# Output stage of an attention and mixture-of-experts layer: four consecutive tokens to a partition

### What is the reference?

```python
x = L0_attn_x
xn = _layernorm(x, axis=-1)
s = _L0_attn_ref(xn, L0_attn_W_qkv, L0_attn_W_out)     # attention, then o @ W_out.T
g = _silu(_L0_ffn_ref(xn, router_w, router_b, we_gate, we_up, we_down))
x = x + s * g

# in _L0_ffn_ref, for each token:
topk_weights, topk_indices = jax.lax.top_k(router_logits, k=2)
topk_weights = jax.nn.softmax(topk_weights, axis=-1)
# output row = sum over the two chosen experts of weight * expert_row
```

### What was edited?

In `combine` a partition now holds tokens 4p to 4p+3 of a chunk. `x` and `out` then move in one contiguous piece of 8 KB a partition. The attention output is kept in DRAM by chunk, so that its four groups are also one piece of 8 KB. The matmul takes every fourth column of the attention chunk as its weights. The row numbers and weights of the tokens must follow the new order: `attend` writes `pos` and `wts` to DRAM in token order, four transfers of 512 elements of 4 bytes in each of its 16 iterations, and `experts` reads them back once, four transfers with 2,048 pieces of 16 bytes each, on the SyncE queue behind the loads of its first block.

```diff
-    attn_d = dram("attnT", (NIT, P, T), f32)
+    attn_d = dram("attnT", (NCH, P, NG, CH), f32)
+    tok_d = [dram("rows_of_tokens", (2, NTOK), i32), dram("weights_of_tokens", (2, NTOK), f32)]
...
+        pos4 = sb("pos4", [P, 2, NCH, TPC], i32)
+        wts4 = sb("wts4", [P, 2, NCH, TPC], f32)
...
 # AttentionPlan
+        put(15, 0.1, "Y", 0)
...
 # attend, SyncE
+                elif kind == "Y":
+                    for src, dst in zip((pos, wts), tok_d):
+                        for m in range(2):
+                            sp.dma_start(dst[m:m + 1, bass.ds(it * CH, CH)].rearrange("o (t p) -> p (o t)", p=P),
+                                         src[:, m, bass.ds(it * TPC, TPC)], allow_slow_non_contiguous=True)\
+                              .then_inc(tok_out, 16)
                 elif kind == "U":
...
-                    sp.dma_start(attn_d[bass.ds(it, 1), :, n * CH:(n + 1) * CH].rearrange("o p t -> (o p) t"),
-                                 ot[:, n % 2, :]).then_inc(ot_out[n % 2], 16)
+                    sp.dma_start(attn_d[bass.ds((it // NG) * CPB + n, 1), :, bass.ds(it % NG, 1), :]
+                                 .rearrange("o p g t -> (o p) (g t)"), ot[:, n % 2, :]).then_inc(ot_out[n % 2], 16)
...
+            sp.wait_ge(tok_out, NIT * 4 * 16)
...
 # experts, SyncE
             load_rows(0, 0)
+            for kept, src in zip((pos4, wts4), tok_d):
+                for m in range(2):
+                    sp.dma_start(kept[:, m, :, :], src[m:m + 1, :].rearrange("o (c p t) -> (o p) c t", p=P, t=TPC))\
+                      .then_inc(tok_in, 16)
             with sp.Fori(0, NBLK // 2) as i:
...
+            sp.wait_ge(tok_in, 4 * 16 + UP)
...
 # combine
-                    batch, at_t = c // CPB, (c % CPB) * CH
-                    sp.dma_start(at[n][:, :, :], attn_d[bass.ds(batch * NG, NG), :, bass.ds(at_t, CH)]
-                                 .rearrange("g p t -> p g t")).then_inc(in_[n], 16)
-                    sp.dma_start(xr[n][:, :, :], x[bass.ds(c * CH, CH), :].rearrange("(t p) d -> p t d", p=P))\
+                    sp.dma_start(at[n][:, :, :], attn_d[bass.ds(c, 1), :, :, :]
+                                 .rearrange("o p g t -> (o p) g t")).then_inc(in_[n], 16)
+                    sp.dma_start(xr[n][:, :, :], x[bass.ds(c * CH, CH), :].rearrange("(p t) d -> p t d", p=P))\
                       .then_inc(in_[n], 16)
...
-                    nc.gpsimd.tensor_copy(ix[n][:, :, :], pos[:, :, bass.ds(c * TPC, TPC)]).then_inc(idx, 1)
+                    nc.gpsimd.tensor_copy(ix[n][:, :, :],
+                                          pos4[:, :, bass.ds(c, 1), :].rearrange("p m o t -> p m (o t)")).then_inc(idx, 1)
...
-                    nc.vector.tensor_copy(wt[n][:, :, :], wts[:, :, bass.ds(c * TPC, TPC)]).then_inc(wt_cp, 1)
+                    nc.vector.tensor_copy(wt[n][:, :, :],
+                                          wts4[:, :, bass.ds(c, 1), :].rearrange("p m o t -> p m (o t)")).then_inc(wt_cp, 1)
...
-                    act.dma_start(out[bass.ds(c * CH, CH), :].rearrange("(t p) d -> p t d", p=P), res[n][:, :, :])\
+                    act.dma_start(out[bass.ds(c * CH, CH), :].rearrange("(p t) d -> p t d", p=P), res[n][:, :, :])\
...
-                            last = nc.tensor.matmul(sps[n][t][:, :], at[n][:, k, t * P:(t + 1) * P], wo[:, k, :],
+                            last = nc.tensor.matmul(sps[n][t][:, :], at[n][:, k, :].rearrange("p (q t) -> p t q", t=TPC)[:, t, :],
+                                                    wo[:, k, :],
                                                     start=k == 0, stop=k == NG - 1)
```

More of the change, by code:

```diff
@@ L88, in build @@
             route(nc, scope, cst, logits, pos, wts, padpos, blk_e, operands)
-            attend(nc, scope, operands, xn_d, attn_d, xs_d, pos, padpos)
-        experts(nc, scope, wg, wu, wd, xs_d, ys_d, ident_sb, blk_e)
-        combine(nc, scope, x, woutT, attn_d, ys_d, pos, wts, out)
+            attend(nc, scope, operands, xn_d, attn_d, xs_d, pos, wts, tok_d, padpos)
+        experts(nc, scope, wg, wu, wd, xs_d, ys_d, ident_sb, blk_e, tok_d, pos4, wts4)
+        combine(nc, scope, x, woutT, attn_d, ys_d, pos4, wts4, out)
 def project(nc, scope, x, wqkvT, rwT, rb, cos, sin, ident, ident_sb, logits, qk_d, v_d, xn_d):
@@ L805, in bank_before, with attend @@
     return i - banks if i >= banks else max(j for j in range(count - banks, count) if j % banks == i) - count
-def attend(nc, scope, operands, xn_d, attn_d, xs_d, pos, padpos):
+def attend(nc, scope, operands, xn_d, attn_d, xs_d, pos, wts, tok_d, padpos):
     f32, f32r, bf16 = mybir.dt.float32, mybir.dt.float32r, mybir.dt.bfloat16
@@ L857, in attend @@
         inverted, z_back = sem("sums_inverted"), sem("inverses_turned")
-        ot_out = [sem(f"attn_stored{n}") for n in range(2)]
+        ot_out, tok_out = [sem(f"attn_stored{n}") for n in range(2)], sem("tokens_stored")
         idx_in, zeroed = sem("index_in"), sem("zeroed")
@@ L1146, in _, with experts @@
             run(NIT, NIT // 2, 0, p.part((-1,)))
-def experts(nc, scope, wg, wu, wd, xs_d, ys_d, ident_sb, blk_e):
+def experts(nc, scope, wg, wu, wd, xs_d, ys_d, ident_sb, blk_e, tok_d, pos4, wts4):
     f32, f32r = mybir.dt.float32, mybir.dt.float32r
@@ L1178, in experts @@
         y_full, y_cp, y_out = sem("y_full"), sem("y_copied"), [sem(f"y_out{n}") for n in range(2)]
-        moved_on = sem("moved_on")
+        moved_on, tok_in = sem("moved_on"), sem("tokens_in")
         block = ctx.enter_context(nc.Block())
@@ L1353, in _, with combine @@
                                 last.then_inc(y_full, 1)
-def combine(nc, scope, x, woutT, attn_d, ys_d, pos, wts, out):
+def combine(nc, scope, x, woutT, attn_d, ys_d, pos4, wts4, out):
     f32, i32 = mybir.dt.float32, mybir.dt.int32
```

### Where does the old version spend its time?

How to read it: one execution, slowest core, us unless ns; L and a number is a source line. 1 busy time by engine, 2 the same in 40 slices (tenths; PEclk the granted TensorE clock), 3 DMA queues, 4 the chain that set the end, 5 groups by cost and what they waited for, 6 DMA issues and landing times. The chain is left out here.

```text
span 4532.1 us, 95313 instructions
## 1 busy us (share of the span) xinstructions
PE 4344.1 (96%) x27420; PEld 2909.1 (64%) x27420; DVE 2919.2 (64%) x5276; ACT 2360.1 (52%) x4767; POOL 2402.9 (53%) x2520
## 2 busy tenths in 40 slices
PE   7999995999999999999999999889999999999888
PEld 5777773455555455555455554379999999999633
DVE  4555557777777777777677777356666666666465
ACT  2222220555555555555555555566666666666411
POOL 2333432788888888887888887811111111111354
PEclk9999995999999999999999999989999999999999
DMA  4555556144332244343243341077777777777797
GB/s 178 185 194 179 177 183 139 44 102 101 92 98 71 67 101 102 94 102 79 59 102 97 94 102 46 31 237 238 233 233 239 232 232 239 234 234 236 242 335 284
DMA packets 365131, 710.25 MB, mean 157 GB/s; under 512 B 37456, under 2 KB 70352, under 8 KB 358480
## 3 DMA queue, kind: packets, MB, share of 16 engines
q1 hardware_dynamic: 292544, 529.74, 39.4%
q0 software_dynamic: 26880, 88.10, 6.0%
q10 hardware_dynamic: 45456, 89.14, 5.2%
HBM read 495.05 MB, written 210.76 MB: 156 GB/s over the span
## 5 line engine op out<-in xcount | busy, mean ns | idle before, releaser
L995 DVE TENSOR_REDUCE attend_piece_max<-attend_s_psum 128x1 f32<-128x512 f32 (+3 forms) x2560 | 1432.7, 603 | 536.6 <-PE attend_s_psum L1083 522.0
L1054 ACT ACTIVATE attend_probsT<-attend_t_psum 128x512 f32<-128x512 f32 (+3 forms) x2560 | 1236.8, 536 | 967.9 <-PE attend_t_psum L1106 927.2
L943 POOL TENSOR_TENSOR attend_prob_sums<-attend_probsT 128x512 f32<-128x512 f32 (+1 forms) x1024 | 1211.3, 1210 | 398.6 <-ACT attend_probsT L1054 397.8
L1083 PE MATMUL attend_s_psum<-attend_operands_k_rows,attend_operands_q_rows 96*128 96x512 f32 (+3 forms) x2560 | 1038.9, 410 | 1.2 <-DVE attend_piece_max L995 1.2
L1106 PE MATMUL attend_t_psum<-attend_operands_q_rows,attend_operands_k_rows 98*128 98x512 f32 (+3 forms) x2560 | 1014.0, 407 | 3.4 <-ACT attend_probsT L1054 3.3
L1250 POOL TENSOR_TENSOR experts_hidden_part<-experts_hidden,experts_hidden_part 128x256 fp32r<-128x256 f32 x288 | 235.3, 817 | 1075.5 <-ACT experts_hidden_part L1292 1075.5
L1228 DVE TENSOR_TENSOR experts_weights_part<-experts_raw,experts_weights_part 128x512 fp32r<-128x512 f32 x876 | 629.7, 751 | 159.0 <-ACT experts_weights_part L1223 141.9
L1106 PEld LDWEIGHTS attend_t_psum<-attend_operands_q_rows,attend_operands_k_rows 98*128 98x128 f32 x2560 | 498.8, 196 | 177.9 <-ACT attend_probsT L1054 105.3
L1116 PE MATMUL attend_o_psum<-attend_probsT,attend_operands_v_blocks 128*32 128x512 f32 (+3 forms) x5120 | 602.9, 543 | 3.4 <-ACT attend_o_sum L1060 3.3
L1083 PEld LDWEIGHTS attend_s_psum<-attend_operands_k_rows,attend_operands_q_rows 96*128 96x128 f32 x2560 | 509.4, 199 | 127.2 <-DVE attend_piece_max L995 71.2
L1223 ACT ACTIVATE experts_weights_part<-experts_raw 128x512 fp32r<-128x512 f32 x876 | 506.0, 618 | 22.3 <-DMA experts_raw<-in_wg 21.2
(11 more groups left out here) (134 smaller groups left out, 4207.5 us busy)
## 6 DMA issues: line engine op xcount, KB each, us to landing
experts_raw<-in_wg SPq DMA_DIRECT2D x73, 1024.0 KB, 5.1
experts_raw<-in_wu SPq DMA_DIRECT2D x73, 1024.0 KB, 5.1
experts_raw<-in_wd SPq DMA_DIRECT2D x73, 1024.0 KB, 6.1
attend_operands_k_rows<-kT_parts SPq DMA_DIRECT2D x48, 1024.0 KB, 14.0
attend_operands_q_rows<-qT_parts SPq DMA_DIRECT2D x192, 256.0 KB, 5.1
experts_x_rows<-sorted_rows SPq DMA_DIRECT2D x73, 512.0 KB, 7.4
expert_rows<-experts_y_rows ACTq DMA_DIRECT2D x72, 512.0 KB, 7.6
qT_parts<-project_rotated_part SPq DMA_DIRECT2D x128, 256.0 KB
```

The source lines that it names most:

```text
L943: nc.gpsimd.tensor_tensor(dst, first, pt[:, b % PR, 0:w], ALU.add).then_inc(added, 1)
L995: nc.vector.tensor_reduce(mx[:, s, h, t, piece:piece + 1], s_ps[i % SU][:, 0:w], AX, ALU.max).then_inc(s_used, 1)
L1054: nc.scalar.activation(pt[:, i % PR, 0:w], t_ps[i % TR][:, 0:w], ACT.Exp, scale=SCALE)\
L1083: last = nc.tensor.matmul(dst[:, 0:w], qt[c][0:KQ, h, t * P:(t + 1) * P], kt[par][0:KQ, h, piece * CH:piece * CH + w], start=piece < c, st ...
```

### How long did it take before?

| | before |
|---|---|
| median of 3 runs | 4537.55 us (4533.74 to 4542.46) |
| profiled execution, its own time | 4533.78 us |
| its span in the trace | 4532.1 us |
| mean granted TensorE clock | 0.980 |
| PE busy over the span | 4344.1 us (96%) |
| `experts` first load issued | 2951.54 us |
| `combine` first load issued | 4259.86 us |
| combine, 4262 to 4532: PE busy | 229.09 of 270 us, clock 0.94 |
| combine, 4262 to 4532: DMA engines | 0.89 busy, 314 GB/s |

### Did it help?

The kernel now needs 2.9% more time.

The changed kernel took 4672.58 us in the median (4658.95 to 4684.67, 4 runs) against 4539.42 us before: 133 us more, a ratio of 1.0292 with a 95% interval of 1.0266 to 1.0318. The profiled execution took 4684.67 us, its span is 4683.0 us and its mean granted clock 0.965 (0.980 before).

A forecast was written before the change was run, and what follows sets the result against it. It took TensorE's wait for loads to bound the output stage, with transfers close to a limit. Output stage -18, reading back +11 and attention stores +2 gave -5 us, 4532 us, range 4500 to 4572 us.

The forecast's parts named there:

- 2 us for the stores during attention: Attention stage: the small stores of rows and weights to DRAM were taken to cost 2 us.
- 11 us for 8,192 pieces of 16 bytes ahead of the second expert block: Start of expert stage: reading back takes 22 us, some 10.6 us of slack hides part, about 11 us idles TensorE.
- half of the 85 ns of a 2 KB piece: Reading back, 512 small pieces an engine: at most 0.085 us each, 44 us; half was taken, 22 us.
- The forecast was 18 us: Output stage: longer pieces and earlier loads win 18 us, less than TensorE's 40.3 us of idle time.
- 13 us of DMA time that longer pieces were to save on two queues: Output stage, second and third queues: pieces four times as long save a tenth of 129 us, 13 us.
- The strided weight load: Output stage: the load, 195 ns before, should stay hidden behind a matmul record of 447 ns.
- The way to a slower kernel: Small pieces cost like 2 KB ones, 33 us waiting before second expert block; output wins only 5: 4566 us; slower 0.35.

### Why was the prediction wrong?

It forecast 4532 us, a small gain; the kernel took 4672.58 us.

**The main cause.** In attention each iteration writes 2,048 words of 4 bytes to DRAM, so that neighbouring words come from neighbouring partitions. These stores alone, added to the kernel before, made it 206 us slower (4746.38 against 4540.43 us). With the same number of 4-byte words, each in 512 bytes of its own, it was 2 us slower (4542.56 us); with four words of a partition side by side in one piece of 16 bytes, 5 us slower (4545.83 us). So it is neither the number of pieces nor the queue nor the size of a word by itself: words of 4 bytes, each a piece of its own, hold each other up where they lie side by side in DRAM. In the changed kernel they were still draining 16 us and more after they were issued, and other packets slowed down with them. Meanwhile TensorE, ScalarE and VectorE stopped together: ScalarE and VectorE waited 98.2 and 81.8 us for semaphores that matmuls raise and that came late, at the place read closely 5.5 to 6.8 us after the modelled ends of the matmuls.

**The step that failed: 2 us for the stores during attention.** It had no row behind it: no store of 4-byte words side by side occurs in the trace of the kernel before. Attention took 152 us more, 2374.6 in place of 2222.5 us. TensorE had been busy there for 2198 of 2222 us, so each of its waits went straight to the time: its idle time rose from 24 to some 125 us. The other 51 us are its own busy time, 2249 us for the same matmuls at a mean granted clock of 0.95 in place of 0.98; behind a stop of 5.81 us the granted clock was 0.58, and a matmul took 0.80 in place of 0.40 us.

**The reading back was oversized: 11 us for 8,192 pieces of 16 bytes ahead of the second expert block.** The rows and weights of the tokens are read once, at the start of the expert stage. That stage kept its length, 1308.3 us before and 1308.6 us after. The price taken for a small piece, half of the 85 ns of a 2 KB piece, was too high. Two transfers of 2,048 pieces each landed 10.4 us after issue behind 3.5 MB of other loads, and the other two in 3.8 us. In the 8 us from 3122 us on, in which most of them passed (GB/s in 40 slices of 0.2 us, and the queue), the low stretch is some 5 us long:
```profile
GB/s 400 389 389 389 369 410 379 181 60 44 43 19 2 7 21 18 31 41 38 27 23 12 13 26 43 38 29 13 15 22 39 91 138 123 205 369 399 399 399 410
...
q1 hardware_dynamic: 8817, 1.21, 95.3%
```
About 5 us for 512 pieces on each engine is 10 ns a piece. Pieces of 16 bytes were cheap both ways, as reads here and as the stores that cost 5 us; single words of 4 bytes, side by side, were tried as writes alone.

The Trainium skill, page "DMA: Bandwidth & Descriptors", section "Specifications", has transfers below 512 bytes done by read-modify-write. The runs are in line with an extra cost of small writes, but show that the size alone does not decide: words of 4 bytes, 512 bytes apart, cost 2 us in all.

**The output stage gained, but less than forecast.** The forecast was 18 us. The stage became 10 us shorter (272.2 to 262.3 us), and with the token traffic left out the whole kernel was 15 us faster (4525.12 against 4540.43 us). Of the 13 us of DMA time that longer pieces were to save on two queues, 12 us came: the SyncE queue took 0.313 x 250 = 78 us before and 0.303 x 244 = 74 us after, ScalarE's queue 0.203 x 250 = 51 us and 0.176 x 244 = 43 us, for the same bytes (29.4 and 16.8 MB). TensorE's wait for the loads fell from 40.3 to 31.6 us, 9 us in place of 18; most of the saved DMA time, 8 of the 12 us, was in ScalarE's stores, for which TensorE does not wait directly. A packet of the gathers took 0.15 us before and after.

**The strided weight load stayed hidden, as forecast.** It went from 195 to 309 ns, below the 442 ns of a matmul record. The page "SBUF — State Buffer" of the Trainium skill, section "Door 1: The DMA port swizzle", has SBUF read in lines of 16 bytes, with a penalty for each access that goes to a new line, and puts the step that is free at 4 elements of float32. The trace is in line with the penalty and not with the free step: at 4 elements the load of 128 columns took 114 ns more. It cost nothing here, as the matmuls of the stage took 228.2 us after and 229.1 us before.

**The way to a slower kernel was named at the wrong place.** It was put at the reading back, 4566 us; nothing was lost there, and 152 us were lost in attention, for which the sum had 2 us.

**What stays open.** Attention took 152 us more in the changed kernel, and the stores alone cost 206 us at the same place of an iteration and 391 us earlier in it (round 8 of its 40 in place of 15); what sets this size was not found. Nor was the way from a slow drain to late semaphores: in eight places of the changed kernel GpSimd waited for a scatter (47.3 us in all), but moving the stores away from the scatter made it worse, so that this is not the main way. Fetches of instructions by DMA were also slow in some of the stops (up to 13.6 us each, before 1.7 us at most), but others, the one read closely among them, have none beside them. How far apart the words must be was tried at 512 bytes only, and whether the words that collide come from different DMA engines was not tried.

### What carries over to other kernels?

Before a layout change is priced by its large transfers, look at the small one that it needs: a store that takes neighbouring words of DRAM from neighbouring partitions, 4 bytes a piece, cost about 14 times what 8 KB pieces won here (206 against 15 us). Give each partition a contiguous run in DRAM (5 us here), or give each word a stretch of its own (2 us). Both were run as stores alone; the pieces that would then be read back were not. Reading 8,192 pieces of 16 bytes was cheap, some 5 us. Where no row of the trace shows a transfer of the kind that a change adds, a small number for it is a guess, and the range has to say so.

### What was not expected of the hardware?

A slow drain of DMA writes can stop engines that have no data in it. TensorE, ScalarE and VectorE stood still for up to 10 us at a time in the changed kernel and went on together: the semaphores by which TensorE hands its results on rose late, at one place seven of them within 0.43 us, 5.5 to 6.8 us after the modelled ends of their matmuls. ScalarE and VectorE lost 98.2 and 81.8 us in such waits in the changed kernel, 347.9 and 303.9 us with the stores at round 8 in place of 15, and nothing with the words 512 bytes apart. In the attention stage the longest time without an update of the semaphores between these engines and GpSimd was 1.2 us before and 9.8 us in the changed kernel, though some updates are missing from that trace. Packets of the queue that scatters rows took 2.3 us each beside that drain and 0.28 us beside the same number of words spread out.
